# A recurrent and attention stack of four blocks: the second attention reordered and its last batch closed group by group, and the products with values of the first attention two slots nearer to their exponentials

**Profiler page.** The page is one execution under the profiler, slowest core; times in us unless marked ns, Lnnn a source line. Parts: engine busy times, 40 slices in busy tenths (PEclk is TensorE's granted clock), DMA queues, the critical chain, the costliest instruction groups (busy, mean ns, idle before and its releaser), DMA issues.

```text
span 750.8 us, 9372 instructions
## 1 busy us (share of the span) xinstructions
PE 629.2 (84%) x3688; PEld 390.0 (52%) x3688; DVE 460.6 (61%) x585; ACT 292.3 (39%) x427; POOL 214.4 (29%) x247
## 2 busy tenths in 40 slices
PE   5798897688769899888798997988976989778776
PEld 2344445456535556454566773444454667445444
DVE  3527869966555676767234448088799656546653
ACT  2322141132515766547436433412312343466450
POOL 1142844330112222211124326038453210222000
PEclk9899998989788999999889999999988899889999
DMA  9500000000765655530000031000000013556600
GB/s 333 242 1 0 1 0 1 1 0 5 190 136 132 184 129 129 128 65 3 1 1 1 0 121 62 0 1 0 1 1 0 1 39 92 131 138 164 142 17 29
DMA packets 15970, 49.23 MB, mean 66 GB/s; under 512 B 2556, under 2 KB 7294, under 8 KB 13344
## 3 DMA queue, kind: packets, MB, share of 16 engines
q1 hardware_dynamic: 15928, 48.65, 24.0%
HBM read 31.47 MB, written 16.96 MB: 65 GB/s over the span
## 4 chain that ended last, share of the span: by engine, by line
PE 59%; DVE 32%; issue 3%; ACT 3%; DMA 2%; SPq 0%; POOL 0%; DVEq 0%; ACTq 0%
DVE mx L1342 6%; PE PS L713 6%; PE PS L916 5%; PE PS L568 5%; PE PS L569 5%; PE PS L930 4%; DVE PS L1152 4%; PE PS L872 3%; PE PS L834 3%; PE PS L630 3%; PE PS L897 3%; PE PS L824 2%; DVE xaP L1167 2%; DVE xm L1122 2%; DVE sx L1167 2%
## 5 line engine op out<-in xcount | busy, mean ns | idle before, releaser
L1342 DVE TENSOR_REDUCE mx<-PS 128x2 f32<-128x1024 f32 (+1 forms) x96 | 117.3, 1222 | 68.3 <-PE PS L872 42.1
L1628 ACT ACTIVATE probs<-PS 128x1024 f32<-128x1024 f32 x96 | 98.3, 1024 | 85.5 <-PE PS L897 85.1
L916 PE MATMUL PS<-probs,vp 128*32 128x256 f32 x768 | 54.9, 407 | 0.0
L687 PE MATMUL PS<-vhi,sel 128*128 128x512 f32 x64 | 37.8, 590 | 17.9 <-DVE xc L1167 5.2
L1763 POOL TENSOR_TENSOR xm<-xm,xaP 128x1024 f32<-128x1024 f32 x20 | 44.2, 2227 | 26.5 <-DVE xm L1122 26.5
L1833 POOL CAST mxs<-mx 128x8 fp32r<-128x8 f32 x32 | 6.2, 193 | 158.2 <-DVE mx L1342 158.2
L1152 DVE TENSOR_TENSOR PS<-PS,kS 128x512 f32<-128x512 f32 x64 | 43.5, 686 | 8.8 <-PE PS L690 8.7
L897 PE MATMUL PS<-stacks 51*128 51x256 f32 x384 | 42.1, 299 | 7.0 <-ACT probs L1628 6.5
L872 PE MATMUL PS<-stacks 49*128 49x512 f32 x128 | 33.5, 519 | 16.1 <-DVE mx L1342 15.6
L1771 POOL TENSOR_TENSOR sq<-sq,rr 128x512 f32<-128x512 f32 x16 | 20.4, 1276 | 79.9 <-DVE sq L1167 79.9
L897 PEld LDWEIGHTS PS<-stacks 51*128 51x128 f32 x384 | 35.5, 199 | 13.7 <-ACT probs L1628 9.4
(11 more groups left out here) (199 smaller groups left out, 1357.5 us busy)
## 6 DMA issues: line engine op xcount, KB each, us to landing
stacks<-planes SPq DMA_DIRECT2D x16, 576.0 KB
planes<-split SPq DMA_DIRECT2D x8, 768.0 KB, 3.8
stacks<-planes SPq DMA_DIRECT2D x16, 384.0 KB
planes<-split SPq DMA_DIRECT2D x8, 512.0 KB, 2.9
wa<-in_wa SPq DMA_DIRECT2D x1, 3328.0 KB, 21.7
wr<-in_w SPq DMA_DIRECT2D x3, 1024.0 KB, 6.3
planes<-split SPq DMA_DIRECT2D x24, 128.0 KB, 2.8
planes<-split SPq DMA_DIRECT2D x8, 256.0 KB, 3.9
```

What stands on the lines that cost most here:

```text
L687: mm(PS[:, bank, :], R("spread", j), vhi[:, n], start=True, stop=False)
L916: last = mm(PS[32 * h:32 * h + 32, 4, (G % 2) * SEQ:(G % 2 + 1) * SEQ], vp[:, place, block + kt, head * VW:head * VW + 32], probs[:, G % 2 ...
L1342: v.tensor_reduce(out, got, AX_X, ALU.max).then_inc(s.max_ready, 1)
L1628: a(probs[:, G % 2, kk, t].rearrange("p e i q -> p e (i q)"), PS[:, 0:2, :], ACT.Exp)\
```

**Old kernel.**

| what | value |
|---|---|
| time, median of 3 | 754.08 us (753.17 to 754.45) |
| the profiled execution | 752.92 us, span 750.8 us |
| TensorE busy | 629.2 us (84%) |
| VectorE busy | 460.6 us (61%) |
| ScalarE busy | 292.3 us (39%) |
| chain that ended last, by engine | PE 59%, DVE 32%, issue 3%, ACT 3%, DMA 2% |
| first score product of the second attention (L878) | begins at 641.24 us |
| last output step (L1292) | ends at 748.22 us |

**Reference program.**

```python
def _L1_xattn_ref(x, latents, attention_mask, ...):          # the first attention: 16 heads of 16 channels, 512 keys
    h = jnp.concatenate([x, latents], axis=1)
    q = (latents @ q_w + q_b).reshape(b, k_len, NH, DH)
    kv = (h @ kv_w + kv_b).reshape(b, p + k_len, NH, DH, 2)
    attn = jnp.einsum('bkhd,bnhd->bhkn', q, kv[..., 0]) / DH
    attn = jax.nn.softmax(jnp.where(full_mask, attn, -jnp.inf), axis=-1)
    attn_out = jnp.einsum('bhkn,bnhd->bkhd', attn, kv[..., 1]) @ out_w + out_b + residual
    ...                                                       # rmsnorm, MLP, residual

def _L3_xattn_ref(hidden_states, audio_kv, mask, ...):       # the second attention, the kernel's last block
    a = _layer_norm(audio_kv, ln_gamma, ln_beta)
    Q, K, V = hidden_states @ Wq.T, a @ Wk.T, a @ Wv.T        # each to 16 heads of 16
    scores = jnp.where(mask, einsum('bhtd,bhsd->bhts', Q, K) * 16 ** -0.5, -inf)
    out = einsum('bhts,bhsd->bhtd', softmax(scores), V) @ Wo.T
    return hidden_states + jnp.tanh(gate) * out
```

**Modification.** In the second attention the products with values move from slot 1 to slot 0 (of the same step), the query projection from slot 0 to slot 1, and the maxima's transpose ahead of `key_score`; the ring of stacked rows has 8 slots, and every unit from the fourth on is sent and stacked one step earlier; the reciprocals of the denominators' sums are split over two steps. The batch before the last is summed, spread and projected in steps 15 to 18. The last batch takes another way: for each group one product with a new constant (`den_pick`) spreads its denominators over the partitions, VectorE inverts and multiplies, and the output projection adds up group by group in banks 2 and 3. In the first attention `probs_times_v` is two slots earlier, ScalarE takes the maxima before the exponential and the products' result before the fourth exponential, and the split of the inverse stands after the third maximum.

```diff
-SLOTS = 6
+STACK_SLOTS = (6, 8)
-PV_AT = ((1, 3), (1,))
+PV_AT = ({1: (4, (2, 3)), 3: (3, (0, 1))}, {0: (4, (0, 1))})
...
             if i == 0:
-                return [("q", b + 1, g)] if more and g < 2 else []
-            rows = {0: [(old >= 0, ("sum", old)), (more, ("k", b + 1, 0, 0))],
-                    1: [(old >= 0, ("den", old, 0)), (old >= 0, ("den", old, 1)), (more, ("k", b + 1, 1, 0))],
+                return []
+            tail = {15: [("sum", 2)], 16: [("den", 2, 0), ("den", 2, 1)], 17: [("o", 2, 0, 0), ("o", 2, 0, 1)],
+                    18: [("o", 2, 1, 0), ("o", 2, 1, 1)]}
+            last = [("dg", k - ATT_STEPS)] if 0 <= k - ATT_STEPS < GROUPS else []
+            if k >= ATT_STEPS:
+                return tail.get(k, []) + last
+            rows = {0: [(old >= 0, ("sum", old)), (more, ("q", b + 1, 0)), (more, ("k", b + 1, 0, 0))],
+                    1: [(old >= 0, ("den", old, 0)), (old >= 0, ("den", old, 1)), (more, ("q", b + 1, 1)),
+                        (more, ("k", b + 1, 1, 0))],
...
-            return [piece for due, piece in rows[g] if due]
+            return [piece for due, piece in rows[g] if due] + tail.get(k, [])
...
+                    if at == 1:
+                        if k == 0:
+                            send_terms(at, 2)
+                        if k == 1:
+                            stack_terms(at, 2)
+                        if k % UNIT_STEPS == 1 and n + 1 < STACK_UNITS:
+                            send_terms(at, n + 1)
+                        if k % UNIT_STEPS == 0 and 2 < n < STACK_UNITS:
+                            stack_terms(at, n)
...
+                    def spread_group(g1):
+                        pe.wait_ge(s.o_kept, G0 + GROUPS * (BATCH - 1) + g1 + 1)
+                        bank = use("dg", g1)
+                        mm(PS[:, bank, 0:SEQ], K("den_pick"), O[:, (BATCH - 1) % 2, g1], start=True, stop=True)\
+                            .then_inc(s.ring_ready, 1)
+
+                    def output_group(g1):
+                        if g1 == 0:
+                            pe.wait_ge(s.max_ready, unit(1, ATT_STEPS, 0))
+                        pe.wait_ge(s.last_on, g1 + 1)
+                        for c in range(CH):
+                            last = mm(PS[:, 2 + c, 0:SEQ], A("o", g1, DIM, c * P, P), O[:, (BATCH - 1) % 2, g1],
+                                      start=g1 == 0, stop=g1 == GROUPS - 1)
+                            if g1 == GROUPS - 1:
+                                last.then_inc(s.last_out, 1)
...
                     for i in range(KT):
                         query_score(i)
+                        due = pieces(at, k, i)
+                        if due and due[0][0] == "m":
+                            maxima_to_rows(due.pop(0)[1])
                         key_score(k - 3, i)
-                        if i in PV_AT[at]:
-                            probs_times_v(k - 4, i - 1)
-                            probs_times_v(k - 4, i)
-                        for name, *which in pieces(at, k, i):
+                        lag, kts = PV_AT[at].get(i, (0, ()))
+                        for kt in kts:
+                            probs_times_v(k - lag, kt)
+                        for name, *which in due:
                             piece[name](*which)
+                        if at == 1 and i == KT - 1 and ATT_STEPS < k < ATT_STEPS + GROUPS:
+                            output_group(k - ATT_STEPS - 1)
+                        if at == 1 and i == KT - 1 and k == ATT_STEPS + GROUPS - 1:
+                            output_group(GROUPS - 1)
...
+                def normalise_group(g1):
+                    o = O[:, (BATCH - 1) % 2, g1]
+                    bank, free = ready("dg", g1)
...
+                    v.reciprocal(rden[:, :], PS[:, bank, 0:SEQ]).then_inc(free, 1)
+                    wait_read(dve, at, "dg", g1)
+                    v.tensor_tensor(o, o, rden[:, :], ALU.mult).then_inc(s.last_on, 1)
...
-                    if at == 1 and not last_step:
+                    if at == 1:
                         maximum(0)
+                        if g == 1 and has(at, k - 1, "sum"):
+                            invert(old, (1,))
+                            split_inverse(old)
                         maximum(1)
-                        if has(at, k, "sum"):
-                            invert(old, (0, 1))
+                        for c in range(CH):
+                            if has(at, k, "o", old, c):
+                                keep_output(old, c)
+                        if g == 0 and has(at, k, "sum"):
+                            invert(old, (0,))
+                        if g == 3 and has(at, k, "sum"):
+                            invert(old + 1, (0, 1))
+                            split_inverse(old + 1)
...
                     if at == 0:
+                        keep_maxima()
                         exponential(0)
-                        keep_maxima()
...
                             keep_k(b + 1, g // 2)
-                            exponential(3)
+                        keep_pv()
+                        exponential(3)
+                        if has(at, k, "k"):
                             round_k(b + 1, g // 2)
...
```

More of the change, by code:

```diff
@@ L86 @@
 CSIZES = dict(mean=P, eps=1, y_eps=1, token_pick=BLOCKS * P, head_mean=P, head_sum=P, reduce=2 * 32, ident=P,
-              head_pick=CH * P, any_pick=P, blocks=BLOCKS, head_var=CH * 32, sums=32)
+              head_pick=CH * P, any_pick=P, blocks=BLOCKS, head_var=CH * 32, sums=32, den_pick=P)
 RSIZES = dict(spread=S * P, sum_pick=GROUPS * P)
@@ L176, in build @@
             split = sb("split", [P, CH, 2, HT + SEQ], F32R, stack=st)
-            stacks = sb("stacks", [P, SLOTS * PAIRS * (HT + SEQ)], F32R, stack=st)
+            stacks = sb("stacks", [P, STACK_SLOTS[0] * PAIRS * (HT + SEQ)], F32R, stack=st)
             O = sb("O", [P, 2, GROUPS, SEQ], stack=st)
@@ L232, in build @@
             ring_ready bank5_free bank6_free bank7_free qhi_ready qlo_ready khi_ready klo_ready rhigh_ready rlow_ready
-            ld_fixed fixed_rows sent0 sent1 stacked0 stacked1
+            last_on last_out last_kept ld_fixed fixed_rows sent0 sent1 stacked0 stacked1
             scores_ready max_ready mhi_ready mlo_ready shift0 shift1
@@ L243, in build @@
                   for at in range(2)]
-        fixed = [nc.dram_tensor(f"fixed{at}", (3, SLOTS * PAIRS * ((HT, SEQ)[at] + SEQ)), F32, kind="Internal").ap()
+        fixed = [nc.dram_tensor(f"fixed{at}", (3, STACK_SLOTS[at] * PAIRS * ((HT, SEQ)[at] + SEQ)), F32, kind="Internal").ap()
                  for at in range(2)]
@@ L322, in fill @@
             more, late = inside and b + 1 < BATCH, inside and b not in early_v(at)
-            if k == STEPS - 1:
+            if at == 0 and k == STEPS - 1:
                 return {0: [("den", old, 0)], 1: [("den", old, 1)]}.get(i, [])
@@ L369, in build @@
                             ends += [piece[:3]]
-                after = {STEPS - 2: [("sum", BATCH - 1)], STEPS - 1: [("o", BATCH - 1, 0), ("o", BATCH - 1, 1)]}.get(k, [])
+                after = []
                 if at == 0:
+                    after += {STEPS - 2: [("sum", BATCH - 1)], STEPS - 1: [("o", BATCH - 1, 0), ("o", BATCH - 1, 1)]}.get(k, [])
                     after += {YMS_STEP: [("yms", 0)], YRS_STEP: [("yrs", 0)],
@@ L386, in stack_rows @@
         def stack_rows(at):
+            SLOTS = STACK_SLOTS[at]
             return stacks[:, 0:SLOTS * PAIRS * width(at)].rearrange("p (s t x) -> p s t x", s=SLOTS, t=PAIRS)
@@ L488, in stack_terms @@
             def stack_terms(at, n):
-                slot = UNIT_STEPS * (n % RING_UNITS)
+                ring_units = STACK_SLOTS[at] // UNIT_STEPS
+                slot = UNIT_STEPS * (n % ring_units)
                 sp.wait_ge(*sent_all(at, n))
-                if n >= RING_UNITS:
-                    sp.wait_ge(s.keyscores_ready, unit(at, UNIT_STEPS * (n - RING_UNITS + 1), 0))
+                if n >= ring_units:
+                    sp.wait_ge(s.keyscores_ready, unit(at, UNIT_STEPS * (n - ring_units + 1), 0))
                 signal, _ = stacked_all(at, n)
@@ L526, in _ @@
                 sp.wait_ge(s.x_out, BATCH * (at + 1))
-                fixed_rows(at, UNIT_STEPS, SLOTS)
+                fixed_rows(at, UNIT_STEPS, STACK_SLOTS[at])
                 stack_terms(at, 1)
@@ L537, in _ @@
                         row = 64 * e + TERM_ROWS + 1
-                        sp.dma_start(query_rows(at)[row:row + 2, k % SLOTS, :, :].bitcast(F32),
+                        sp.dma_start(query_rows(at)[row:row + 2, k % STACK_SLOTS[at], :, :].bitcast(F32),
                                      mrow[4 * e:4 * e + 4, k % 2, :]).then_inc(shift[k % 2], 16)
                     n = k // UNIT_STEPS + 2
-                    if n < STACK_UNITS:
+                    if at == 0 and n < STACK_UNITS:
                         if k % UNIT_STEPS == 0:
@@ L555, in _ @@
```

(98 more changed lines are left out.)

1 line of the change is left out of this document (removed).

**Effect.** The edit cost 0.79% of the run time.

| | median us | range, executions | ratio to the kernel before, 95% interval |
|---|---|---|---|
| before, beside it | 753.17 | 751.54 to 755.01, 7 | |
| changed | 759.72 | 756.47 to 762.80, 7 | 1.0079 (1.0052 to 1.0107) |

The account below looks back on a forecast made before the run. The prediction took both attentions to be bound by TensorE's order of work, with holes waiting for VectorE or a DMA. Four second-attention savings totalling 18 us, less about 4 us, with the first within 1 us, gave 740 us, range 733 to 748 us.

Parts of the forecast that it names:

- The closing saves 7 us: End of second attention, last products with values to last output step: 12.2 us becomes about 5 us, 7 us saved.
- Products with values fill the hole of 0.84 us in steps with an output projection: Second attention: products of 1.00 us stand where TensorE waits for the maximum before its second score; four steps, 3 us.
- One step more of lead takes both waits for stacked rows away, 5 us: Second attention: earlier stacked rows remove score waits of 2.68 and 1.02 us and most of the slow stretch, about 5 us.
- Dividing the reciprocal over two steps saves 1.5 us in each of two batches: Second attention: reciprocal of 1.77 us and its split, ahead of a maximum in two batches, are divided; 3 us saved.
- The first attention stays within 1 us, as the earlier maxima give a little back: First attention: earlier products wait for ScalarE's copy; later split and earlier maxima give a little back; change within 1 us.
- The products there wait for ScalarE's copy: First attention: waits up to 0.69 us in most of 16 steps, about 9 us; second keeps 5 us; 758 us; slower 0.04.
- About 4 us against it, from the third batch's reciprocal in one piece and waits for the maxima's rows: Second attention: whole reciprocal and split ahead of last group's maximum, plus maxima's-row waits in shorter steps, cost about 4 us.

**Why the prediction was wrong.**

The forecast was 740 us with a range of 733 to 748 us; the kernel took 759.7 us beside 753.2 us. Forecast were 18 us saved in the second attention less 4 us, and a first attention within 1 us.

The main cause, measured: three moves that looked neutral or helpful each put time into TensorE's order of work, as weight loads that no longer ran ahead, a wait for a bank, and waits for transfers. Together they cost 13.4 us: with those three alone put back (maxima's transposes behind the keys' scores and ScalarE's order with them, the second attention's reciprocal in one piece, its transfers as before) and the rest of the change kept, the kernel took 745.5 us, against 758.9 us for the changed kernel beside it and 753.7 us for the kernel before. Even then 8.2 us were saved and not the 14 us that had been forecast.

Point by point:

- *The closing saves 7 us.* Right. From the last products with values to the last output step the chain has 5.1 us instead of 12.2 us.
- *Products with values fill the hole of 0.84 us in steps with an output projection.* Right as a mechanism: in such steps the second score waits for nothing, and they last 4.8 us instead of 5.5 us where nothing else waits. But the gain was handed on: with the three parts put back, the waits for maxima in the second attention fell from 12.8 to 7.8 us and the waits for stacked rows rose from 4.0 to 9.3 us.
- *One step more of lead takes both waits for stacked rows away, 5 us.* Wrong. The step counted only when a unit is asked for. The larger ring needs constant rows of 72 KB instead of 48 KB in each half first, and the queue stood 6.2 us for them instead of 2.9 us; after that, maxima's rows were issued behind units that were themselves late. TensorE waited 6.8 us for transfers (1.8 us for stacked rows and 5.0 us for maxima's rows) where it had waited 4.4 us. With the transfers put back alone the kernel took 757.4 us; the interval of its ratio meets that of the changed kernel, so it is the trace that places this loss: the second attention took 109.2 us instead of 112.8 us.
- *Dividing the reciprocal over two steps saves 1.5 us in each of two batches.* Wrong, and the sign too. The forecast looked at VectorE alone. The bank of the sums stays taken until the second half has read it, and in step 9 the ring hands that very bank to the transposes of the maxima, at the head of TensorE's order: 2.35 us of waiting, a slow stretch behind it, a step of 9.7 us instead of 6.1 us. With the reciprocal put back whole alone the kernel took 755.7 us, about 5 us less than the changed one relative to the kernel before; its trace shows 3.8 us of that in the second attention.
- *The first attention stays within 1 us, as the earlier maxima give a little back.* Wrong. The later split of the inverse did give something back (one step took 8.8 us instead of 11.2 us). But the earlier maxima were booked as a gain in waiting, and the cost of the place they took was not looked at. The transposes between the two kinds of scores keep weight loads from running ahead: 1.17 us instead of 0.90 us from the first score to the next work, 3.9 us more over steps 4 to 16. With the transposes and ScalarE's order put back alone in both attentions the kernel took 754.7 us; with the whole first attention put back 755.2 us, about 4.8 us less than the changed one relative to the kernel before.
- *The products there wait for ScalarE's copy*, the forecast's way to a slower kernel: true but small. The trace has four such waits of at most 0.4 us, 1.5 us in all, in steps with a key copy, and the new order of the first attention without the moved transposes was still 1.2 us faster over steps 4 to 16 than the old one.
- *About 4 us against it, from the third batch's reciprocal in one piece and waits for the maxima's rows.* About the right size: the waits for maxima's rows were 5.0 us, though behind late units, and the longest wait for a maximum in the last step with scores for the maxima was 1.64 us where it had been 0.84 us.

A part of the difference between single traces is the clock. Kernels with the same instructions in the first three steps of the first attention took 26.55 to 31.41 us for them, as TensorE stayed at 1.2 GHz for a longer or shorter time. Whether the changed order also lengthens this stretch on average wasn't settled: four executions with the transposes ahead took 26.55 to 31.41 us there (29.1 us on average), and four with them behind, two of them with the old first attention, 25.33 to 26.93 us (26.1 us). It matters for the first attention: of the 4.8 us that come back when it is put back whole, the stretches behind those three steps show only 1.5 us in the traces (2.6 us less 1.2 us given back), and a longer slow stretch would fit the rest; that is not shown.

**What to carry to other kernels.**

Before an operation is moved within an engine's order, look at three things that a sum of durations doesn't show: which weight load it keeps from running ahead, which buffer a later reader now holds for longer and who gets that buffer next, and what has to land before the first use of a larger ring. Where each of several moves is priced by itself, ask what the shortened step will wait for next; here it was the transfer that the longer steps had hidden. And where a change of several parts loses, undo the parts one by one and then together: the sum told three small losses from one seen three times.

**What the runs showed of the hardware that was not expected.**

A pair of transposes of 0.38 us costs TensorE 0.3 us more between two kinds of scores than behind them, with the same work around it: in one step laid side by side, loads ran under the product ahead where both stood in the same arrangement of rows (0.11 us after its start), and began with their own product where the arrangement changed, with 0.22 to 0.33 us ahead in which the loads stood still.

Waits have a price beyond their length. After waits of 1.75 to 3.27 us the products ran at half speed: sixteen products with values took 1.93 us instead of 1.07 us, four scores 0.80 us instead of 0.50 us. The Trainium skill, "TensorE: Matmul & The Clock Gate", section "What's actually happening", says that the throttled clock is the engine's resting state and activity releases it; the trace agrees, with a granted clock of 0.50 in whole stretches after the idle scores at the start of the first attention and 1.00 later. What was not expected is the spread. With the same instructions one kernel was back at a clock of 1.00 from 230 us on, and another stood at 0.50 until after 240 us, with first scores within 0.5 us of each other.
